# Two heads in four of the output projection as exact fp32r codes in two passes, scaled on VectorE and added by GpSimd onto the rows of x

## The chip, the cores and the metric

One Trainium2 chip, all eight of its cores. The program is the same on each; cores 0 to 3 work on the first sequence of the batch and cores 4 to 7 on the second, and each core of a group of four owns every fourth token. The metric is the device time of the slowest core, in microseconds (us). Engines are called PE (TensorE, matrix products), DVE (VectorE), ACT (ScalarE), POOL (GpSimd) and SP (SyncE, which issues the DMA transfers). PEld in the rows is the loading of PE's stationary operand.

## The reference

One transformer layer, 512 wide, on 2 x 512 tokens. All weights of the attention are 4-bit codes with one scale for each 128 input rows and output column:

```python
def _dequant(codes, scales):
    return (codes.astype(jnp.float32) - 8.0) * jnp.repeat(scales, GS, axis=0)
...
x = x + attention(layernorm(x))
x = x + ffn(layernorm(x))
...
q, k, v = (x @ _dequant(c, s) for c, s in ...)       # 32 heads for q, 8 for k and v, 128 wide each
attn = softmax(rope(q) @ rope(k).T / sqrt(128) + causal mask)
out = (attn @ v).reshape(b, s, 32 * 128) @ _dequant(o_codes, o_scales)
...
ffn = (silu(n @ gate.T) * (n @ up.T)) @ down.T       # n = rms-normalised rows with ln_w, 1792 wide inside
```

A head is 128 wide and a group of scales covers 128 input rows, so every head has exactly one scale per output column in the output projection. That is what the change uses.

## The kernel before, in words

A core has 128 tokens of its own (queries) and works out keys and values for all 512 tokens of its sequence. The attention runs over 8 groups; group g is one key/value head and its 4 query heads. In the step names `@g` is the group.

For each group: `project.K0..K3`, `Q0..Q3`, `V0..V3` multiply the four 128-row blocks of the normalised x (split in two f16 parts, `xt_hi` and `xt_lo`) by the codes as f16 integers. Each of these products goes to one of two PSUM banks and is taken from there with its scale, the first of four by ACT (`scaled`), the other three by DVE (`summed`). A bank must be emptied before PE fills it again, which ties PE's row of products to DVE and ACT. Then follow the rotary embedding (`swap` on ACT, `cosine`, `sine`, `rope_sum` on POOL for K and on DVE or POOL for Q), `scores` (four tiles of query rows, one causal tile longer each), `masked` on DVE, `exp` on ACT, `recip` on DVE, `normed` on POOL, `turn` (PE transposes the probabilities), `copy_pt` on ACT, and `values`, which multiplies by V into PSUM bank 6 (`o_bank`). `copy_o` on ACT takes this to `o_sb`.

The output projection is, before, one fp32 product for each of the 32 heads: `weigh.n@g` on DVE (L748) makes the float weights of a head out of int32 codes and scales into `o_weights`, a buffer of two groups, and `out.n@g` on PE (L946) adds the product to PSUM bank 7 (`y_bank`). `own` (L996) puts the core's own rows of x into that bank first, as a product with the identity.

When all 32 products are there, the second norm is taken from `y_bank` (`y.stats`, `y.center`, ...), and the FFN runs in 12 `unit`s on PE: the first two as fp32 products, the rest as three fp32r products on weights split into `w_hi` and `w_lo` by ACT and DVE. This last part ends the program.

Every engine runs its steps strictly in the order of a table (`PE_STEPS`, `DVE_STEPS`, `ACT_STEPS`, `POOL_STEPS`, `SP_STEPS`), and waits at each step for semaphores. A step that waits holds everything behind it on its engine. SP issues all loads from one queue; the load of the codes and the scales of group g's output projection (`load.O@g`, two transfers of 1 MB) waits until group g - 2 has been weighed, since both have two buffers.

## Time and profile before

| | |
|---|---|
| median of 3 runs | 188.0 us (187.93 to 188.23) |
| the profiled execution's own time | 189.23 us |
| span of its slowest core (core 5) | 187.4 us |
| spans of the eight cores | 183.5 to 187.4 us |
| PE busy on core 5 | 171.6 us (92%), 928 matrix products |
| DVE busy | 149.6 us (80%), 349 instructions |
| ACT busy | 104.7 us (56%) |
| POOL busy | 88.7 us (47%), 89 instructions |
| read from HBM | 42.50 MB |

A profile is of one execution, on its slowest core. The execution's own time has some 1.8 us around the span. A busy share is an average over the whole span, in which the attention takes the first three quarters and the FFN the last; what bounds the kernel has to be read stage by stage. The end of a matrix product is modelled in the trace, so the spacing of the starts tells PE's pace better than the length of one.

### The profile page before, as it was taken

What the parts mean: (1) busy time and instruction counts of PE and PEld (TensorE: products, weight loads), DVE (VectorE), ACT (ScalarE), POOL (GpSimd) and SP (SyncE); (2) the same over time, 40 slices, a digit from 0 to 9 for tenths busy, and PEclk for the clock granted to TensorE, in tenths of its full rate; (3) what the DMA queues carried; (4) which work ended last, traced back from release to release, by engine and by line L of the source; (5) the groups of instructions that cost most, each with busy time, mean ns of one, the idle gap of its engine ahead of it and who ended that gap; (6) DMA issues with size and microseconds to landing.
All of it is one profiled execution on the core that took longest, in us unless ns stands there. A gap on an engine that the chain in (4) does not pass through costs nothing. (4 is left out here: it accounts for less than half of the span.)

```text
span 187.4 us, 3076 instructions; the slowest of 8 cores (183.5 to 187.4 us)
## 1 busy us (share of the span) xinstructions
PE 171.6 (92%) x928; PEld 110.4 (59%) x928; DVE 149.6 (80%) x349; ACT 104.7 (56%) x234; POOL 88.7 (47%) x89
## 2 busy tenths in 40 slices
PE   6865586799989999999999999999999999999993
PEld 6754152276366566576466556555665547888881
DVE  1866998897999998897899988679629947888951
ACT  3244449678666883939977738363570551532600
POOL 2037997758679586785999458721310000000000
PEclk9999999999999999999999999999999998888888
DMA  5999969999992997999699896493999997000001
GB/s 171 215 304 332 315 171 295 287 274 324 355 323 72 280 315 257 299 308 311 219 315 261 295 264 191 143 247 94 302 276 317 367 343 267 2 0 0 2 0 56
DMA packets 8512, 42.96 MB, mean 229 GB/s; under 512 B 944, under 2 KB 1328, under 8 KB 4528
## 3 DMA queue, kind: packets, MB, share of 16 engines
q1 hardware_dynamic: 8496, 42.77, 74.1%
q8 instruction: 7, 0.11, 0.3%
q14 instruction: 9, 0.07, 0.1%
HBM read 42.50 MB, written 0.26 MB: 228 GB/s over the span
## 5 line engine op out<-in xcount | busy, mean ns | idle before, releaser
L446 POOL TENSOR_SCALAR probs<-probs,recips 128x128 f32<-128x128 f32 (+3 forms) x32 | 23.3, 731 | 26.9 <-DVE recips L740 25.7
L946 PE MATMUL bank<-o_weights,o_sb 128*128 128x512 f32 x64 | 31.6, 600 | 0.0
L898 PE MATMUL bank<-xt_hi,codes 128*128 128x512 f16 x60 | 22.9, 381 | 5.8 <-DVE part L719 2.1
L723 DVE SCALAR_TENSOR_TENSOR part<-bank,scales_sb,part 128x512 f32<-128x512 f32 x32 | 23.9, 746 | 4.4 <-ACT part L595 1.2
L748 DVE SCALAR_TENSOR_TENSOR o_weights<-codes_in,o_scales_sb 128x512 f32<-128x512 int32 x32 | 22.7, 729 | 3.8 <-DMA o_scales_sb<-o_scales 3.8
L624 ACT ACTIVATE swapped<-acc 64x512 f32<-64x512 f32 x32 | 20.1, 629 | 6.4 <-DVE acc L719 5.7
L403 POOL TENSOR_SCALAR codes<-codes_in 128x512 f16<-128x512 int32 (+1 forms) x17 | 21.4, 1257 | 4.5 <-DMA codes_in<-qkv_codes 3.2
L898 PE MATMUL bank<-xt_lo,codes 128*128 128x512 f16 x60 | 22.7, 379 | 0.0
L907 PE MATMUL bank<-roped 128*128 128x128 f32 (+3 forms) x64 | 22.3, 440 | 0.0
L602 ACT ACTIVATE probs<-probs,lowest 128x128 f32<-128x128 f32 (+3 forms) x32 | 17.8, 558 | 7.0 <-DVE lowest L733 6.9
L894 PE MATMUL bank<-xt_hi,codes 128*128 128x128 f16 x128 | 17.3, 219 | 3.6 <-POOL codes L403 2.9
L719 DVE SCALAR_TENSOR_TENSOR part<-bank,scales_sb,part 128x128 f32<-128x128 f32 x64 | 18.0, 342 | 2.8 <-ACT part L592 1.3
L733 DVE CUSTOM_DVE_ANT_0 probs<-bank,mask_sb 128x128 f32<-128x128 f32 (+3 forms) x32 | 15.2, 483 | 5.7 <-PE bank L907 4.6
L938 PE MATMUL bank<-pt,v_sb 128*128 128x128 f32 (+3 forms) x70 | 18.6, 411 | 0.0
L894 PEld LDWEIGHTS bank<-xt_hi,codes 128*128 128x128 f16 x128 | 12.3, 98 | 9.5 <-POOL codes L403 3.6
L610 ACT ACTIVATE pt<-bank 128x128 f32<-128x128 f32 (+3 forms) x32 | 13.3, 434 | 7.5 <-PE bank L916 7.4
L894 PE MATMUL bank<-xt_lo,codes 128*128 128x128 f16 x128 | 17.2, 219 | 0.0
L938 PEld LDWEIGHTS bank<-pt,v_sb 128*128 128x128 f32 x70 | 12.4, 190 | 7.8 <-issue 4.8
L898 PEld LDWEIGHTS bank<-xt_hi,codes 128*128 128x128 f16 x60 | 5.9, 98 | 18.7 <-DVE acc L719 3.5
L592 ACT ACTIVATE part<-bank,scales_sb 128x128 f32<-128x128 f32 x32 | 9.1, 368 | 10.6 <-PE bank L894 10.6
L946 PEld LDWEIGHTS bank<-o_weights,o_sb 128*128 128x128 f32 x64 | 11.0, 191 | 6.0 <-issue 3.6
L595 ACT ACTIVATE part<-bank,scales_sb 128x512 f32<-128x512 f32 x16 | 10.9, 682 | 6.0 <-PE bank L898 4.7
(99 smaller groups left out, 351.1 us busy)
## 6 DMA issues: line engine op xcount, KB each, us to landing
codes_in<-qkv_codes SPq DMA_DIRECT2D x8, 1024.0 KB, 11.0
codes_in<-o_codes SPq DMA_DIRECT2D x8, 1024.0 KB, 7.2
o_scales_sb<-o_scales SPq DMA_DIRECT2D x8, 1024.0 KB, 10.2
codes_in<-qkv_codes SPq DMA_DIRECT2D x16, 256.0 KB, 10.2
codes_in<-down_w SPq DMA_DIRECT2D x1, 3584.0 KB, 18.0
gate<-gate_w SPq DMA_DIRECT2D x3, 1024.0 KB, 13.3
up<-up_w SPq DMA_DIRECT2D x3, 1024.0 KB, 15.3
up<-x SPq DMA_DIRECT2D x4, 256.0 KB, 3.7
```

The lines of the kernel that those rows point to most:

```text
L403: last = ops.tensor_scalar(dst, src, -8.0, 1.0, ALU.add, ALU.mult)
L446: last = ops.tensor_scalar(p, p, by, 1.0, ALU.mult, ALU.mult)
L602: nc.scalar.activation(p, p, ACT.Exp, bias=lowest[:, nn:nn + 1], scale=-1.0, accum_out=sums[:, nn:nn + 1]).then_inc(p_exp, 1)
L624: nc.scalar.activation(swapped[to, w], acc[of, w], ACT.Copy).then_inc(swap_done[w], 1)
L719: last = nc.vector.scalar_tensor_tensor(out=head_of(dst, h), in0=head_of(src[:], h), scalar=by, in1=head_of(so_far, h), op0=ALU.mult, op1= ...
L723: last = nc.vector.scalar_tensor_tensor(out=dst, in0=src[:], scalar=by, in1=so_far, op0=ALU.mult, op1=ALU.add)
L748: nc.vector.scalar_tensor_tensor(out=o_weights[:, g % 2, n], in0=codes_in[:, g % 2, O_AT + n * HID:O_AT + (n + 1) * HID], scalar=-8.0, in1 ...
L894: last = nc.tensor.matmul(to, wq[:, h, kb], own, start=xx is xt_hi, stop=xx is xt_lo)
L898: last = nc.tensor.matmul(dst[:], wk[:, kb], xx[:, kb], start=xx is xt_hi, stop=xx is xt_lo)
L907: nc.tensor.matmul(s_bank[nn % 2][:, 0:seen(n)], roped[:, g % 2, Q, n * P:(n + 1) * P], roped[:, g % 2, K, 0:seen(n)], start=True, stop=Tr ...
L938: last = nc.tensor.matmul(to[:, u:end], v_sb[:, t], pt[:, t, u:end], start=t == 0, stop=t == end - 1)
L946: nc.tensor.matmul(y_bank[:], o_sb[:, g % 2, n * OWN:(n + 1) * OWN], o_weights[:, g % 2, n], start=False, stop=nn == NH - 1).then_inc(out_ ...
```

## The change

In groups 0 to 6 the heads 2 and 3 (`EXACT = 2`) are no longer weighed. Their codes minus 8 are small integers, which ACT turns into fp32r (`exact@g`, 128x1024). The heads' attention output is split into a high and a low fp32r part: `o_hi@g` on ACT and `o_lo@g` on DVE, both read from `o_bank`. PE multiplies codes by both parts (`exact_out.n@g`, two fp32r passes) into `o_bank` itself, since the values are out of it by then. DVE multiplies the 128x512 product by the head's scales (`scale_exact.n@g`), and POOL adds it to `own`, the core's rows of x (`to_own.n@g`). `own` therefore joins `y_bank` late, after all 14 of these additions. Group 7 and the heads 0 and 1 of every group stay as they were. `o_weights` becomes a ring of 6 heads. The five tables of steps are new throughout.

```diff
+EXACT = 2
+SCALED = HPG - EXACT
+WEIGHTS = 6
+EXACT_GROUPS = 7
...
 POOL_STEPS = in_order("""
...
-    normed.3@5 cosine.K@7 sine.K@7 rope_sum.K@7 normed.0@6 normed.1@6 normed.2@6 cosine.Q@7 normed.3@6 normed.0@7
-    normed.1@7 normed.2@7 normed.3@7""")
...
+    to_own.0@5 to_own.1@5 normed.2@7 normed.1@7 normed.3@7 to_own.0@6 to_own.1@6""")
...
 def load_codes(g, w):
     if w == O:
-        after(sp, o_weighed, HPG * (g - 1))
+        after(sp, o_weighed, out_at(g - 1, 0))
+        after(sp, exact_set, min(g - 1, EXACT_GROUPS))
...
     if w == O:
+        after(sp, exact_scaled, exact_at(g - 1))
         sp.dma_start(o_scales[:, g % 2], o_scale_dram[g]).then_inc(o_scale_in[g % 2], 16)
...
+def add_to_own(g, n):
+    i = EXACT * g + n
+    pool.wait_ge(exact_scaled, i + 1)
...
+    nc.gpsimd.tensor_tensor(own[:], own[:], scaled_o[:, i % 2], ALU.add).then_inc(own_added, 1)
...
+def high_o(g):
+    act.wait_ge(pv_done, g + 1)
+    nc.scalar.activation(o_hi[:].rearrange("p (h t c) -> p t h c", h=EXACT, c=OWN_T),
+                         all_heads(o_bank[:])[:, :, SCALED:], ACT.Copy).then_inc(o_hi_set, 1)
+
+def exact_codes(g):
+    act.wait_ge(code_in[O][g % 2], 16 * (g // 2 + 1))
+    after(act, exact_done, exact_at(g - 1))
+    nc.scalar.activation(o_exact[:, g % 2], codes_in[:, g % 2, O_AT + SCALED * HID:O_AT + HPG * HID],
+                         ACT.Copy, bias=-8.0).then_inc(exact_set, 1)
...
+def low_o(g):
+    dve.wait_ge(o_hi_set, g + 1)
+    dve.wait_ge(o_set, g + 1)
...
+    nc.vector.tensor_tensor(to, all_heads(o_bank[:])[:, :, SCALED:], of, ALU.subtract).then_inc(o_lo_set, 1)
+
+def scale_exact(g, n):
+    i = EXACT * g + n
+    dve.wait_ge(exact_done, i + 1)
+    dve.wait_ge(o_scale_in[g % 2], 16 * (g // 2 + 1))
+    after(dve, own_added, i - 1)
+    at = slice((SCALED + n) * HID, (SCALED + n + 1) * HID)
+    nc.vector.tensor_tensor(scaled_o[:, i % 2], o_bank[:], o_scales[0:OWN, g % 2, at],
+                            ALU.mult).then_inc(exact_scaled, 1)
...
 def values(g, half):
...
     after(pe, o_set, g)
+    after(pe, exact_scaled, exact_at(g))
...
+def exact_out(g, n):
+    i = EXACT * g + n
+    if n == 0:
+        pe.wait_ge(exact_set, g + 1)
+        pe.wait_ge(o_lo_set, g + 1)
+    else:
+        pe.wait_ge(exact_scaled, i)
...
+    nc.tensor.matmul(o_bank[:], o_hi[:, at], codes_of, start=True, stop=False)
+    nc.tensor.matmul(o_bank[:], o_lo[:, at], codes_of, start=False, stop=True).then_inc(exact_done, 1)
...
-    pe.wait_ge(own_in, 16)
-    nc.tensor.matmul(y_bank[:], ident[:], own[:], start=True, stop=False)
+    pe.wait_ge(own_added, EXACT * EXACT_GROUPS)
+    nc.tensor.matmul(y_bank[:], ident[:], own[:], start=False, stop=False)
```

Two places in the order of the instructions. The first is PE at the end of the attention, from the values of group 6 to the values of group 7. `pt,v_sb` is `values`, `ident,acc` and `ident,probs` are transposes, `o_weights,o_sb` is `out`. Before:

```order
L938 MATMUL bank6<-pt,v_sb 128x128
L924 MATMUL bank3<-ident,acc 128x128 x4
L946 MATMUL bank7<-o_weights,o_sb 128x512 x2
L916 MATMUL bank3<-ident,probs 128x128 x2
L916 MATMUL bank2<-ident,probs 128x128 x3
```

Now, where the products with `o_exact` are `exact_out`:

```order
L1015 MATMUL bank6<-pt,v_sb 128x128
L1023 MATMUL bank7<-o_weights,o_sb 128x512
L1000 MATMUL bank3<-ident,acc 128x128 x4
L1023 MATMUL bank7<-o_weights,o_sb 128x512
L1035 MATMUL bank6<-o_exact,o_hi 128x512
L1036 MATMUL bank6<-o_exact,o_lo 128x512
L992 MATMUL bank3<-ident,probs 128x128 x2
L992 MATMUL bank2<-ident,probs 128x128 x3
L1023 MATMUL bank7<-o_weights,o_sb 128x512
L1035 MATMUL bank6<-o_exact,o_hi 128x512
L1036 MATMUL bank6<-o_exact,o_lo 128x512
```

Behind the values of a group now stand its two exact products, each of two passes into bank 6, with other work between the two. The second place is DVE around the projections of group 7, from the last K product (the `acc` row) on. Before, where `o_weights` rows are `weigh` and `probs,lowest` rows are `masked`:

```order
L723 SCALAR_TENSOR_TENSOR acc<-bank1,scales_sb,part 128x512
L748 SCALAR_TENSOR_TENSOR o_weights<-codes_in,o_scales_sb 128x512
L733 ISA probs,lowest<-bank5,mask_sb 128x256
L733 ISA lowest 128x1
L733 ISA probs,lowest<-bank4,mask_sb 128x384
L733 ISA lowest 128x1
L748 SCALAR_TENSOR_TENSOR o_weights<-codes_in,o_scales_sb 128x512
L719 SCALAR_TENSOR_TENSOR part<-bank1,scales_sb,part 128x4x32 x4
L719 SCALAR_TENSOR_TENSOR part<-bank0,scales_sb,part 128x4x32 x4
```

Now, where `scaled_o` rows are `scale_exact`:

```order
L778 SCALAR_TENSOR_TENSOR acc<-bank1,scales_sb,part 128x512
L803 SCALAR_TENSOR_TENSOR o_weights<-codes_in,o_scales_sb 128x512
L821 TENSOR_TENSOR scaled_o<-bank6,o_scales_sb 128x512
L788 ISA probs,lowest<-bank4,mask_sb 128x128
L788 ISA lowest 128x1
L795 RECIPROCAL recips<-sums 128x1
L774 SCALAR_TENSOR_TENSOR part<-bank1,scales_sb,part 128x4x32 x4
L774 SCALAR_TENSOR_TENSOR part<-bank0,scales_sb,part 128x4x32 x4
L821 TENSOR_TENSOR scaled_o<-bank6,o_scales_sb 128x512
```

Two scalings, which read a PSUM bank and wait for PE, stand in the place of weighings, which read only SBUF.

## Rows read from the trace of the kernel before

**Rows 1.** Two of the cores: span and mean granted clock of PE.

```profile
core 3: 186.4 us, clock 0.982
...
core 5: 187.4 us, clock 0.965
```

**Rows 2.** Windows: stretch; busy us, (count) of PE, PEld, DVE, ACT, POOL; clock; DMA.

```profile
60.00:70.00 10.00, 10.00 (x61) 5.77 (x60) 9.68 (x27) 7.85 (x22) 7.26 (x7) 1.00 0.97 291
...
100.00:110.00 10.00, 10.00 (x45) 5.68 (x44) 9.33 (x25) 7.27 (x18) 6.91 (x7) 1.00 0.91 283
...
160.00:170.00 10.00, 10.00 (x44) 8.37 (x43) 8.28 (x8) 4.63 (x5) 0.00 (x0) 0.81 0.00 1
```

**Rows 3.** The chain that ended last: start, us, what.

```profile
119.21 2.16 PE bank L938 x8
...
126.17 0.43 PE bank L898 x2
...
127.47 0.44 PE bank L916 x4
...
129.62 1.50 PE bank L907 x4
...
140.44 4.29 PE bank L946 x10
...
155.29 6.30 PE bank L1044 x24
```

**Rows 4.** Timeline of PE, start and us: the first product of groups 1, 4, 7.

```profile
22.49 0.38 PE L898 MATMUL bank<-xt_hi,codes 128*128 128x512 f16 x1
...
60.30 0.38 PE L898 MATMUL bank<-xt_hi,codes 128*128 128x512 f16 x1
...
103.64 0.38 PE L898 MATMUL bank<-xt_hi,codes 128*128 128x512 f16 x1
```

**Rows 5.** Timeline of DVE, start and us, around 60 us.

```profile
59.40 0.75 DVE L723 SCALAR_TENSOR_TENSOR part<-bank,scales_sb,part 128x512 f32<-128x512 f32 x1
60.07 0.41 DVE L733 CUSTOM_DVE_ANT_0 probs<-bank,mask_sb 128x256 f32<-128x256 f32 x1
...
60.89 0.69 DVE L435 TENSOR_TENSOR swapped<-swapped,rope_q_sb 128x512 f32<-128x512 f32 x1
61.49 0.74 DVE L723 SCALAR_TENSOR_TENSOR acc<-bank,scales_sb,part 128x512 f32<-128x512 f32 x1
62.16 0.68 DVE L748 SCALAR_TENSOR_TENSOR o_weights<-codes_in,o_scales_sb 128x512 f32<-128x512 int32 x1
62.76 0.15 DVE L740 RECIPROCAL recips<-sums 128x1 f32<-128x1 f32 x1
...
67.31 1.13 DVE L719 SCALAR_TENSOR_TENSOR part<-bank,scales_sb,part 128x128 f32<-128x128 f32 x4 [0.17 <-PE bank L894]
```

**Rows 6.** Groups by form: the nearest to the new operations; busy us, mean ns.

```profile
L467 POOL TENSOR_TENSOR roped<-roped,swapped 128x512 f32<-128x512 f32 x8 | 10.7, 1342 | 0.6
...
L476 ACT ACTIVATE w_hi<-codes_in 128x1024 fp32r<-128x1024 f32 x1 | 1.1, 1053 | 0.0
...
L844 DVE TENSOR_TENSOR result<-bank,y 128x512 f32<-128x512 f32 x1 | 0.7, 691 | 3.9 <-PE bank L1044 3.9
...
L757 DVE TENSOR_TENSOR ht_lo<-bank,ht_hi 128x256 fp32r<-128x256 f32 x1 | 0.4, 412 | 0.0
...
L637 ACT ACTIVATE ht_hi<-bank 128x256 fp32r<-128x256 f32 x1 | 0.4, 384 | 2.0 <-PE bank L1052 2.0
```

**Rows 7.** Timelines of POOL and DVE: two operations on SBUF that overlap.

```profile
94.24 1.27 POOL L467 TENSOR_TENSOR roped<-roped,swapped 128x512 f32<-128x512 f32 x1
...
95.03 1.02 DVE L435 TENSOR_TENSOR swapped<-swapped,rope_q_sb 128x512 f32<-128x512 f32 x1
```

**Rows 8.** Timelines of SP and DVE: group 7's output scales, issue and first use.

```profile
129.47 0.43 SPq L518 DMA_DIRECT2D o_scales_sb<-o_scales  x1
...
139.42 1.90 DVE L748 SCALAR_TENSOR_TENSOR o_weights<-codes_in,o_scales_sb 128x512 f32<-128x512 int32 x3 [3.85 <-DMA o_scales_sb<-o_scales]
```

More of the change, by code:

```diff
@@ L171 @@
[L171 to L173 removed]
+    project.K0@1 project.K1@1 project.K2@1 turn_v@0 project.K3@1 project.Q0@1 project.Q1@1 project.Q2@1 scores.0@0
+    scores.1@0 project.Q3@1 scores.2@0 project.V0@1 project.V1@1 project.V2@1 scores.3@0 project.V3@1 turn.0@0
@@ new lines @@
+    turn.1@0 project.K0@2 project.K1@2 project.K2@2 project.K3@2 project.Q0@2 turn.2@0 project.Q1@2 project.Q2@2
+    scores.0@1 scores.1@1 turn.3@0 project.Q3@2 turn_v@1 project.V0@2 project.V1@2 project.V2@2 values.1@0
+    project.V3@2 project.K0@3 scores.2@1 turn.0@1 project.K1@3 project.K2@3 scores.3@1 project.K3@3 project.Q0@3
+    exact_out.0@0 scores.0@2 project.Q1@3 turn.1@1 project.Q2@3 scores.1@2 turn.2@1 project.Q3@3 out.0@0 project.V0@3
+    project.V1@3 project.V2@3 scores.2@2 project.V3@3 turn_v@2 project.K0@4 turn.3@1 project.K1@4 project.K2@4
@@ new lines @@
+    turn.0@2 exact_out.1@0 project.K3@4 project.Q0@4 scores.3@2 project.Q1@4 project.Q2@4 values.1@1 project.Q3@4
+    out.1@0 scores.0@3 project.V0@4 turn.1@2 turn.2@2 exact_out.0@1 project.V1@4 project.V2@4 turn_v@3 scores.1@3
+    exact_out.1@1 project.V3@4 project.K0@5 turn.3@2 scores.2@3 project.K1@5 project.K2@5 values.1@2 project.K3@5
+    project.Q0@5 scores.3@3 project.Q1@5 turn.0@3 exact_out.0@2 project.Q2@5 turn.1@3 scores.0@4 project.Q3@5 out.0@1
+    project.V0@5 turn.2@3 out.1@1 project.V1@5 project.V2@5 turn_v@4 scores.1@4 project.V3@5 exact_out.1@2
@@ new lines @@
+    project.K0@6 scores.2@4 project.K1@6 project.K2@6 turn.3@3 scores.3@4 project.K3@6 turn.0@4 project.Q0@6
+    values.1@3 project.Q1@6 project.Q2@6 out.0@2 turn.1@4 turn.2@4 project.Q3@6 out.1@2 project.V0@6 exact_out.0@3
+    scores.0@5 turn_v@5 scores.1@5 project.V1@6 project.V2@6 scores.2@5 out.0@3 turn.3@4 project.V3@6 exact_out.1@3
+    project.K0@7 turn.0@5 scores.3@5 project.K1@7 project.K2@7 values.1@4 project.K3@7 project.Q0@7 out.1@3 scores.0@6
+    exact_out.0@4 turn.1@5 turn.2@5 project.Q1@7 project.Q2@7 scores.1@6 exact_out.1@4 out.0@4 turn.3@5 project.Q3@7
@@ new lines @@
+    project.V0@7 turn_v@6 scores.2@6 turn.0@6 project.V1@7 values.1@5 scores.3@6 out.1@4 exact_out.0@5 project.V2@7
+    turn.1@6 scores.0@7 scores.1@7 turn.2@6 project.V3@7 exact_out.1@5 turn.3@6 scores.2@7 scores.3@7 turn.0@7
+    values.1@6 out.0@5 turn_v@7 out.1@5 exact_out.0@6 turn.1@7 turn.2@7 out.0@6 exact_out.1@6 turn.3@7 out.1@6
+    values.0@7 values.1@7 own@0 out.0@7 out.1@7 out.2@7 out.3@7 warm.z@6 warm.z@5 warm.z@4 warm.z@0 warm.z@1 warm.z@7
+    warm.z@2 warm.z@3 z.turn@0 unit.0@0 unit.1@0 unit.2@0 turn_h.0@0 unit.3@0 unit.4@0 unit.5@0 turn_h.1@0 unit.6@0
@@ L337, in turn_of, with by_weights, out_at, exact_at @@
             return turn_of_v(g) + 1 + n
+        def by_weights(g):
+            return SCALED if g < EXACT_GROUPS else HPG
+        def out_at(g, n):
+            return sum(by_weights(i) for i in range(max(g, 0))) + n
+        def exact_at(g):
+            return EXACT * min(max(g, 0), EXACT_GROUPS)
         def pv_part(g, half):
@@ L667, in emit @@
                 shared(act, nc.scalar, name, at, g)
+                if name == "o_hi":
+                    high_o(g)
+                if name == "exact":
+                    exact_codes(g)
                 if name == "copy_o" and has_part(g, int(at)):
```

176 lines of the change are left out of this document (93 added, 83 removed).

## The prediction

> **What bounds the kernel now.** I read the cores first. Core 5 is the slowest at 187.4 us, core 3 stands at 186.4 us with hardly any loss of clock, so two different cores lie within 1 us at the end [rows 1]. I work on core 5 and say at the end what core 3 does to the answer.
>
> The windows come next. From 60 us on PE is busy without a break, DVE over 9 us in 10, ACT and POOL about 7 to 8 in 10 [rows 2]. A busy share cannot tell PE from DVE here, since both are full. So I cut the attention into four stretches and compare what each engine has to do in a stretch with what the stretch took.
>
> The work comes from the tables of steps times a pace. PE: a product of K or V (two passes of 512 columns) 0.43, a Q product with as many columns the same, 0.45 with its eight pieces, a transpose 0.11, values 2.16 a group, a tile of scores 0.215 for each 128 columns, and an fp32 `out` 0.86 (five in 4.29) [rows 3]. DVE, from one start to the next: 0.67 for a product of K or V, and with the wait on the sum before it about 0.72; 1.10 for a Q product; 0.60 to 0.61 for `sine`, `rope_sum` and `weigh`; 0.3 to 0.7 for a mask [rows 5].
>
> Stretch A runs from the first product of group 1 (22.49) to that of group 4 (60.30), 37.8 us [rows 4]. PE's work is 29.6, DVE's 36.0: DVE sets it. Stretch B, groups 4 to 6 up to 103.64, took 43.3; the sums are PE 41.9 and DVE 40.8, and taking the larger of the two group by group (13.45, 14.23, 15.5) 43.2. Stretch C, from there to the end of the last scores at 131.12 (129.62 + 1.50), took 27.5; PE has 26.8, DVE only 18.1. Stretch D, from there to the last `out` at 144.73 (140.44 + 4.29), took 13.6, and PE's work is 13.6 [rows 3, 4]. So the larger of PE and DVE explains every stretch: the sums make 119.6 us and the trace 122.2, which leaves 2.7 for waits (1.8 in A, 0.2 in B, 0.7 in C).
>
> **The change, part by part.** *PE.* An fp32r pass of 512 columns took 6.30 / 24 = 0.2625 us where the clock granted was 0.81 of the full 2.4 GHz [rows 2, 3], so 0.213 at full clock, which is what the attention has. Two passes are 0.43 against 0.86. Over 14 heads PE loses 6.0 us of work. `own` is one product as before, only later.
>
> *DVE.* 14 weighings at 0.61 go. 14 scalings come; the same form, one operand in PSUM and one in SBUF, is the last sum, 0.691 busy against 0.68 for a weighing in the timeline, and I take 0.64 from start to start [rows 5, 6]. 7 `o_lo` come, of the form of the 256-column `ht_lo`, 0.41 [rows 6]. Together +3.4 us. So PE gets lighter and DVE heavier, and where DVE sets the pace the change costs.
>
> *ACT.* 7 conversions of 1,024 codes at 1.05 and 7 `o_hi` at 0.38; `copy_o` gets shorter by 0.2 [rows 6]. That is 1.2 us a group of some 14, and takes ACT from 7.3 to 7.9 in 10 to about 8.3: hidden in a queue that still has gaps, but any of these steps that waits holds `scaled`, `exp` and `copy_pt` behind it.
>
> *POOL.* 14 additions at 1.34 [rows 6], 18.8 us, from 7 in 10 to about 9. `normed`, `rope_sum` and the code conversions stand behind them. Hidden while POOL stays below full.
>
> *The sums again, with the new tables.* A: DVE has 3 weighings, one scaling and one `o_lo` where it had 5 weighings, and one mask and two rope steps move on to B; 34.1 for 36.0, PE 27.9. Gain 1.9. B: DVE 43.1, PE 41.9, group by group the larger (14.44, 13.67, 15.61) 43.7 for 43.2: loss 0.5. C: PE had 11 `out`s there and has 3 and 4 exact products: 21.65 for 26.8, DVE 19.05, so PE still sets it. Gain 5.2. D: 9 `out`s before; 8, two exact products and `own` now: 14.4 for 13.6. Loss 0.9. The FFN keeps its work and its bound, PE. Sum: -1.9 + 0.5 - 5.2 + 0.9 = -5.7.
>
> *New waits.* I keep the 2.7 us of waits. DVE gets 21 steps that wait for PE, ACT or POOL in the place of 14 that mostly had their data, seven more; a short wait is 0.17 [rows 5], and with the part that falls in C, where DVE has room, I charge 0.1 each, 0.7. Bounds: nothing if the order hides them all, and 21 x 0.17 = 3.6 if none.
>
> *Three chains that could surface.* (1) The output scales. Before, `weigh` at 139.42 ended a DVE wait of 3.85 us for group 7's scales, issued at 129.47: 10 us to land [rows 8], and the last `out`s start at 140.44, just behind. Now the issue waits for the second scaling of group 5. From that exact product to `out.0@7` PE has 13.3 us of work; less the scaling (about 0.75) and a weighing, 11.8 us to land. It no longer has 3 MB of FFN weights issued right behind it, only 1 MB. Behind it on SP stand only that last FFN chunk and the down weights. I count nothing; 15 us to land would cost 3. (2) `own` on PE waits for all 14 additions. Between the last exact product and `own` PE has 3.5 us (a transpose 0.44, an `out` 0.86, values 2.16); scaling and addition take 0.1 + 0.64 + 0.1 + 1.34 = 2.2. Hidden by 1.3 us. (3) Bank 6 serves values and exact products in turn, so values of a group wait for the second scaling of the group before. The shortest distance on PE is 2.05 us in group 6, against 0.75 if DVE comes at once.
>
> *The port.* `sine` took 1.02 us beside 0.69 when it started 0.79 us into a POOL sum: 0.33 lost [rows 5, 7]. A DVE step with both inputs in SBUF waits for POOL here, and 14 more POOL sums are coming. But 14 of the 48 such DVE steps go, since a scaling reads PSUM; I set the two against each other and count nothing.
>
> By the Trainium skill, page "SBUF — State Buffer", section "Who interferes with whom", a DVE instruction with two SBUF inputs contends with a GpSimd instruction that reads SBUF, and whichever issues first holds the shared pair for the whole instruction. The overlap of `sine` and the POOL sum agrees in kind; its 0.33 us is less than the 0.48 that were left of the POOL sum, so the trace shows less than full blocking. It speaks against this change, and is a rival below.
>
> **Sum.** -5.7 + 0.7 = -5.0, which I shade to -4.9 for the 0.1 us that the first FFN steps of DVE may be late. The profiled execution's 189.23 us would become 184.3. The median of the runs is 188.0, 1.2 below it, so 183.1 us there. Core 3, with its clock almost whole, would move by the same amount or more if its scales came late too; the slowest core stays one of the two kinds.
>
> **The rivals.** *In-order queues eat half.* DVE, ACT and POOL at 8 to 9 in 10 each, one waiting on the next. For it: A already loses 1.8 us over its sum in the same condition [rows 4]. Against: B, with both at the limit, loses 0.2. Price: the 3.6 us of unhidden waits in the place of 0.7, so -2.0: 186.0 us.
>
> *The port.* 34 DVE steps with two SBUF inputs are left in some 100 us, and 18.8 us of POOL sums: about 6 starts fall into one, each waiting for half of 1.34 us on average, 4.3 us if no weighing that goes is set against it. Then 187.4 us.
>
> *Slower: the hand-over of bank 6.* Each of the 7 groups passes values, `o_hi`, `o_lo`, product, scaling, product, scaling through one bank, and a scaling also waits for POOL's addition two before. If DVE reaches the second scaling behind a Q product (1.10) and an addition that is late by its own 1.34, values start 1.1 to 1.3 us late beyond the slack of the close groups. It decides from 0.7 us a group on (4.9 / 7); at 1.0 a group it is +2.1: 190.1 us. Against it: in five of the seven groups the distance on PE is over 2.2 us.
>
> *The passes are not cheaper.* If two fp32r passes behind fp32 products cost 0.86, PE saves nothing and DVE's 3.4 us and `own` stay: 188 to 190 us. The 24 passes in a row speak against it.
>
> **How the numbers follow.** The forecast 183.1 us (its own range 180.8 to 185.0) has 0.62. It reaches below because core 3's kind may be slowest and gain more, if its output scales come in time. Queues eat half: 0.20. The port: 0.06. Bank 6: 0.09. Passes: 0.03. For 8 in 10 the range goes from 180.8 to 187.0, which takes in the forecast and the queues. A change within 0.2% (0.4 us) is about what a measurement of this kernel can't tell from none; the port's case and the edge of the queues give it 0.05. Slower is bank 6 and most of the passes, with a part of the port's case: 0.11. Faster 0.84.
>
> **What would show it.** Right: PE's exact passes start 0.21 us apart; the first product of group 4 comes at about 58.5, that of group 7 at about 102.5, the last scores end near 125, the last `out` near 140, and the FFN takes as long as before. DVE's scalings take 0.69 and `o_lo` 0.41. Wrong: PE gaps in front of values that end with a scaling (bank 6); weighings of 1 us and more (port); `scaled` or `exp` on ACT behind a conversion that waits for its codes (queues); DVE waiting for scales of group 7 with PE idle behind it; or a loss of clock in the FFN that now meets other cores.

## The result, and the profile after

The changed kernel takes 186.19 us (median of 4 runs, 186.16 to 186.36) where the kernel before takes 187.97 (187.45 to 188.23) on the same chip: ratio 0.9928, 95% interval 0.9900 to 0.9955. Beside two later groups of runs the same kernel gave 0.9856 (0.9807 to 0.9906) and 0.9845 (0.9811 to 0.9878). So it is faster, between the medians by 1.8, 2.8 and 2.4 us, and the forecast of 4.9 us was too high. In four of the runs below (early rotation, later weighing, and the first two that join them) cores 4 to 7 were at a lower granted clock throughout, so their times are not compared, and stretches behind 50 us are read on cores 0 to 3 alone.

The cores of the profiled execution; its own time is 186.22 us [rows 1]:

```profile
core 2: 184.1 us, clock 0.991
core 3: 180.2 us, clock 0.991
```

In three other executions the slowest core was core 5, 2 and 3, at 184.0 to 184.1 us each time. The time is that of the worst of eight, so I read all eight cores. I cut each core's PE timeline at the marks of the prediction: first product of group 1, of group 4, of group 7, end of the last scores, last `out`; the last row runs to the end of PE's last product. All stretch lengths below are differences of those starts and ends; in brackets the least and the most of the eight cores, in us.

```
stretch             before              forecast  after               difference to forecast
A                   38.1 (37.6-39.0)    35.9      38.3 (37.0-40.4)    +2.4
   first third      12.2 (11.7-13.4)              13.5 (12.2-15.3)
   other two        25.9 (25.6-26.1)              24.9 (24.6-25.7)
B                   43.3 (43.3-43.4)    43.9      44.7 (44.7-44.9)    +0.8
   last third       15.3                          16.75
C                   27.5 (27.5)         22.3      22.7 (22.2-23.5)    +0.4
D                   13.7 (13.6-14.0)    14.4      14.5 (14.5)          +0.1
last out to end     36.8 (35.6-39.5)    as before 35.55 (35.5-35.6)
```

Forecast here is the sum of work plus the waits kept (1.8 in A, 0.2 in B, 0.7 in C); the 0.7 us of new waits that the prediction charged stand in no stretch. B and D repeat to 0.2 us on every core, A and C do not. The 39.1 and 39.5 us from the last `out` to the end, on cores 4 and 5 before, went with a granted clock of 0.81; no core shows it here. So in these two executions the slowest core before was slow at the end, and the slowest after is slow at the start.

Core 3 has the shortest A. Its windows are the three thirds of B, then C and D (columns as in [rows 2]):

```profile
60.05:74.04 13.99, 13.75 (x87) 8.18 (x86) 13.63 (x38) 11.02 (x26) 13.65 (x14) 1.00 0.96 322
74.04:88.01 13.97, 13.97 (x88) 8.64 (x86) 13.14 (x37) 12.11 (x28) 12.28 (x12) 1.00 0.89 300
88.01:104.74 16.73, 16.00 (x95) 10.17 (x95) 16.35 (x44) 12.88 (x32) 14.70 (x15) 1.00 0.84 277
104.74:126.98 22.24, 22.24 (x123) 14.45 (x123) 20.09 (x59) 16.93 (x42) 19.57 (x19) 1.00 0.85 272
126.98:141.52 14.54, 14.54 (x60) 8.80 (x60) 12.09 (x20) 8.31 (x16) 7.58 (x7) 1.00 0.64 238
```

DVE is busy 43.1 of the 44.7 us of B, POOL 40.6; in C and D PE alone is full. On DVE and ScalarE the new operations cost what [rows 5, 6] said; POOL's additions took 1.43 us on the mean for 1.34. Groups by form on core 3:

```profile
L605 POOL TENSOR_TENSOR own<-own,scaled_o 128x512 f32<-128x512 f32 x14 | 20.0, 1427 | 1.9 <-DVE scaled_o L821 1.6
L803 DVE SCALAR_TENSOR_TENSOR o_weights<-codes_in,o_scales_sb 128x512 f32<-128x512 int32 x18 | 15.5, 874 | 0.0
L821 DVE TENSOR_TENSOR scaled_o<-bank,o_scales_sb 128x512 f32<-128x512 f32 x14 | 9.6, 685 | 3.2 <-PE bank L1036 2.3 <-POOL own L605 0.9
L682 ACT ACTIVATE o_exact<-codes_in 128x1024 fp32r<-128x1024 int32 x7 | 7.4, 1050 | 1.7 <-DMA codes_in<-o_codes 1.6
...
L813 DVE TENSOR_TENSOR o_lo<-bank,o_hi 128x256 fp32r<-128x256 f32 x7 | 2.9, 414 | 0.3 <-ACT o_hi L676 0.3
```

The row furthest out of line is that of the weighings: 874 ns on the mean, against 0.68 us in [rows 5]. The worst of them, in the timelines of POOL, DVE and PE on core 3 (L459 is `sine`):

```profile
87.44 1.27 POOL L459 TENSOR_TENSOR swapped<-swapped,rope_k_sb 128x512 f32<-128x512 f32 x1
...
87.56 1.71 DVE L803 SCALAR_TENSOR_TENSOR o_weights<-codes_in,o_scales_sb 128x512 f32<-128x512 int32 x1
89.19 0.74 DVE L778 SCALAR_TENSOR_TENSOR acc<-bank,scales_sb,part 128x512 f32<-128x512 f32 x1
...
89.99 0.39 PE L974 MATMUL bank<-xt_hi,codes 128*128 128x512 f16 x1 [0.73 <-DVE acc L778]
```

The weighing starts 0.12 us behind a POOL step, lasts 1.03 us too long, and PE waits for the sum behind it. This wait falls into the last third of B, the one that grew.

The start on POOL, before (core 5, L467 is group 0's `rope_sum` of K) and after (core 3, L491 the same):

```profile
21.00 1.27 POOL L467 TENSOR_TENSOR roped<-roped,swapped 128x512 f32<-128x512 f32 x1
```

```profile
20.45 1.90 POOL L427 TENSOR_SCALAR codes<-codes_in 128x2048 f16<-128x2048 int32 x1 [3.09 <-DMA codes_in<-qkv_codes]
22.91 1.26 POOL L484 TENSOR_TENSOR roped<-acc,rope_k_sb 128x512 f32<-128x512 f32 x1 [0.57 <-DMA rope_q_sb<-rope_q]
...
27.28 1.67 POOL L491 TENSOR_TENSOR roped<-roped,swapped 128x512 f32<-128x512 f32 x1
```

Before, K of group 0 was rotated at 22.1 to 23.6 us on the eight cores; now at 27.8 to 29.9, because POOL first waits 3.09 us for group 1's Q codes and converts them. The change moved that conversion ahead of the rotation, and the rope tables behind the Q codes.

On core 2 the same start went on: PE waited 1.02 us for the conversion of group 1's V codes on ScalarE, then 0.98 for ScalarE again, and then ran at a lower clock. Windows of core 2:

```profile
25.00:30.00 5.00, 3.64 (x38) 2.52 (x39) 3.95 (x12) 2.61 (x6) 4.84 (x4) 1.00 0.93 282
30.00:35.00 5.00, 3.00 (x13) 1.35 (x11) 3.72 (x16) 4.00 (x10) 4.15 (x4) 0.91 1.00 331
35.00:40.00 5.00, 4.51 (x14) 1.48 (x13) 2.93 (x8) 3.53 (x9) 2.94 (x3) 0.75 0.58 226
```

And in C core 2 shows a third thing: SP issues two FFN loads, then group 5's output codes, and ScalarE waits for these with `copy_o`, `o_hi` and `copy_v` behind it. All eight cores have this wait, of 1.6 to 3.4 us; on cores 1, 3 and 4 it cost PE nothing (C is 22.2).

```profile
93.81 1.10 SPq L548 DMA_DIRECT2D gate<-gate_w  x1
94.95 0.88 SPq L548 DMA_DIRECT2D up<-up_w  x1
104.06 0.33 SPq L541 DMA_DIRECT2D codes_in<-o_codes  x1
...
112.76 1.06 ACT L682 ACTIVATE o_exact<-codes_in 128x1024 fp32r<-128x1024 int32 x1 [3.21 <-DMA codes_in<-o_codes]
...
114.96 0.47 PE L1035 MATMUL bank<-o_exact,o_hi 128*128 128x512 f32 x1 [0.59 <-DVE o_lo L813]
```

### The profile page after: what moved, and what is told of

The parts are those of the page before. It is cut to its first block, busy times and chain, and to the rows that moved or that the text cites. A ratio compares the mean times of both kernels' runs of the same rounds, so it can differ in the third digit from the quotient of the medians.

```text
span 184.1 us, 3152 instructions; the slowest of 8 cores (179.8 to 184.1 us)
## 1 busy us (share of the span) xinstructions
PE 164.3 (89%) x928; PEld 106.5 (58%) x928; DVE 154.7 (84%) x356; ACT 112.6 (61%) x248; POOL 106.4 (58%) x103
## 4 chain that ended last, share of the span: by engine, by line
PE 47%; DMA 12%; DVE 8%; issue 4%; POOL 3%; ACT 0%; DVEq 0%; ACTq 0%
PE bank L1135 11%; DMA codes_in<-qkv_codes 7%; PE bank L1023 6%; PE bank L1015 6%; DMA codes_in<-o_codes 5%; PE bank L983 4%; PE bank L1108 4%; PE bank L974 4%; PE bank L992 3%; PE bank L970 3%; POOL codes L427 2%; PE bank L1035 1%; PE bank L1036 1%; DVE w_lo L508 1%; DVE part L778 1%
## 5 line engine op out<-in xcount | busy, mean ns | idle before, releaser
L470 POOL TENSOR_SCALAR probs<-probs,recips 128x128 f32<-128x128 f32 (+3 forms) x32 | 20.6, 649 | 12.5 <-DVE recips L795 12.2
L427 POOL TENSOR_SCALAR codes<-codes_in 128x512 f16<-128x512 int32 (+1 forms) x17 | 20.7, 1220 | 9.0 <-DMA codes_in<-qkv_codes 6.6
L983 PE MATMUL bank<-roped 128*128 128x128 f32 (+3 forms) x64 | 23.4, 457 | 0.1
L974 PE MATMUL bank<-xt_lo,codes 128*128 128x512 f16 x60 | 23.2, 387 | 0.0
L605 POOL TENSOR_TENSOR own<-own,scaled_o 128x512 f32<-128x512 f32 x14 | 20.0, 1426 | 1.9 <-DVE scaled_o L821 1.6
L1023 PE MATMUL bank<-o_weights,o_sb 128*128 128x512 f32 x36 | 18.2, 602 | 0.0
L970 PEld LDWEIGHTS bank<-xt_hi,codes 128*128 128x128 f16 x128 | 12.3, 98 | 8.0 <-issue 3.1
L1015 PEld LDWEIGHTS bank<-pt,v_sb 128*128 128x128 f32 x70 | 12.3, 190 | 7.4 <-issue 4.4
L788 DVE CUSTOM_DVE_ANT_0 probs<-bank,mask_sb 128x128 f32<-128x128 f32 (+3 forms) x32 | 15.2, 480 | 1.4 <-PE bank L983 1.0
L803 DVE SCALAR_TENSOR_TENSOR o_weights<-codes_in,o_scales_sb 128x512 f32<-128x512 int32 x18 | 15.8, 889 | 0.0
## 6 DMA issues: line engine op xcount, KB each, us to landing
up<-up_w SPq DMA_DIRECT2D x3, 1024.0 KB, 13.5
```

The source lines that it names most:

```text
L427: last = ops.tensor_scalar(dst, src, -8.0, 1.0, ALU.add, ALU.mult)
L470: last = ops.tensor_scalar(p, p, by, 1.0, ALU.mult, ALU.mult)
L605: nc.gpsimd.tensor_tensor(own[:], own[:], scaled_o[:, i % 2], ALU.add).then_inc(own_added, 1)
L970: last = nc.tensor.matmul(to, wq[:, h, kb], own, start=xx is xt_hi, stop=xx is xt_lo)
L974: last = nc.tensor.matmul(dst[:], wk[:, kb], xx[:, kb], start=xx is xt_hi, stop=xx is xt_lo)
L983: nc.tensor.matmul(s_bank[nn % 2][:, 0:seen(n)], roped[:, g % 2, Q, n * P:(n + 1) * P], roped[:, g % 2, K, 0:seen(n)], start=True, stop=Tr ...
```

## The experiments

In all of them only one or a few steps of the order tables move, unless said.

**Group 1's V codes loaded earlier.**

```diff
-  load.Q@1 load_small.rope_k@0 load_small.rope_q@0 load.K@4 load_small.own@0 load_small.mask@0 load.Q@2 load.K@3 load.V@1
+  load.Q@1 load_small.rope_k@0 load_small.rope_q@0 load.V@1 load.K@4 load_small.own@0 load_small.mask@0 load.Q@2 load.K@3
```

> The load of group 1's V codes is issued ahead of that of group 4's K codes, at about 13 us instead of 19 to 24. Theory (late codes): the changed kernel lost its gain in the first third of stretch A, where the cores took 12.25 to 15.33 us (mean 13.5) from the first product of group 1 to that of group 2, because ScalarE waited for these codes, PE behind it, and on some cores the clock granted to PE then fell. Then no core waits for these codes any more, the first third is 12 to 13 us on every core, the mean over the cores of stretch A goes from 38.3 to about 37, and the slowest core, and with it the time, loses 1 to 2.5 us (184 to 185). Rival (stretch A is longer than its sum because of DVE's own waits, on ScalarE and PE, wherever the codes are): the wait for the codes goes, but stretch A stays at 38 on the mean and the time at 186.2 +/- 0.3.

184.8 us, ratio 0.9800 (0.9758 to 0.9841). No core's ScalarE waits for these codes any more, yet the first third stayed at 13.0 to 14.9 us, mean 13.7. The theory of the V codes fell: another wait, PE for POOL's rotation of group 0 (1.1 to 1.2 us on five cores), stood right behind. The time's interval does not part this run from the changed kernel's two later ones.

**Additions on 32 of 512 columns.**

```diff
-                nc.gpsimd.tensor_tensor(own[:], own[:], scaled_o[:, i % 2], ALU.add).then_inc(own_added, 1)
+                nc.gpsimd.tensor_tensor(own[:, 0:SHORT], own[:, 0:SHORT], scaled_o[:, i % 2, 0:SHORT], ALU.add).then_inc(own_added, 1)
```

> POOL adds 32 of the 512 columns of each scaled product, so 15 of 16 columns of the exact heads' products are left out of the output; DVE, PE and ScalarE do as before. Theory (the additions cost stretch B its length, by the port that DVE's two-input steps share with POOL, or by POOL's full queue): stretch B goes from 44.7 us back to 43.3 to 43.9, the weighings from a mean of 0.88 us to 0.70 to 0.75, and the time falls by about 1 us. Rival (stretch B is DVE's own work, which is now 43.1 us busy in it): B stays at 44.5 or more and the time within 0.4 us of 186.2.

B is 43.85 us on all eight cores, the forecast's 43.9; 184.62 us, 0.9788 (0.9742 to 0.9834), an interval that meets those of the changed kernel's later runs. The mean of the five weighings in B fell only from 1.03 to 0.86, but the long one is gone, since POOL's `sine` now comes earlier against it (POOL, then DVE, core 2):

```profile
85.39 1.27 POOL L460 TENSOR_TENSOR swapped<-swapped,rope_k_sb 128x512 f32<-128x512 f32 x1
...
86.52 0.69 DVE L804 SCALAR_TENSOR_TENSOR o_weights<-codes_in,o_scales_sb 128x512 f32<-128x512 int32 x1
```

**Fillings for additions.** Two fillings of 600 columns stand for each addition, since one of 1,280 had no room in SBUF.

```diff
-                nc.gpsimd.tensor_tensor(own[:], own[:], scaled_o[:, i % 2], ALU.add).then_inc(own_added, 1)
+                nc.gpsimd.memset(filler[:], 0.0).then_inc(filled, 1)
+                pool.wait_ge(filled, i + 1)
+                nc.gpsimd.memset(filler[:], 0.0).then_inc(own_added, 1)
```

> In the place of each addition POOL fills 600 columns of a tile of its own with zeros twice, the second filling after the first: about 0.65 us each by the 0.42 us for 384 columns at the start of the trace, 1.4 us with the wait between. The products of the exact heads are left out of the output. POOL's queue is held as long as by the additions, but nothing is read from SBUF. With additions of 32 columns stretch B was 43.85 us on every core, with the full ones 44.7. Theory port (POOL reading SBUF holds up DVE's steps with two SBUF inputs): B is 43.7 to 44.0, with weighings as short as with the short additions. Theory queue (POOL's other steps come late): B stays at 44.5 or more. If both have a part, B lies between, and the part above 43.85 is the queue's.

B is 45.25 on every core; 185.97 us, 0.9876 (0.9814 to 0.9939). That is the outcome named for the queue theory (44.5 or more), and above the changed kernel's own 44.7. With POOL's queue held, other POOL steps that read SBUF start just ahead of weighings again: on core 5 `sine` at 88.09 and the weighing at 88.24, 1.67 us long, in the last third (16.70), and one of 1.77 in the first third (14.66). Against the short additions these two are 0.98 and 0.51 longer, and their thirds 0.87 and 0.52. The fillings themselves held nothing up: steps with two SBUF inputs that overlapped one, as at 99.28 below, took 0.68.

```profile
88.09 1.27 POOL L462 TENSOR_TENSOR swapped<-swapped,rope_k_sb 128x512 f32<-128x512 f32 x1
...
98.91 0.60 POOL L610 MEMSET filler<- 128x600 f32 x1
...
88.24 1.67 DVE L808 SCALAR_TENSOR_TENSOR o_weights<-codes_in,o_scales_sb 128x512 f32<-128x512 int32 x1
...
99.28 0.68 DVE L494 TENSOR_TENSOR roped<-roped,swapped 128x512 f32<-128x512 f32 x1
```

So the two theories were not the alternatives that I had made of them. The additions lengthen B through POOL's queue, by the moments at which it lets POOL's other steps start, and the price is then paid at the port.

**One weighing later.**

```diff
-  summed.V2@5 weigh.1@2 summed.V3@5 scale_exact.1@2 masked.1@4 summed.K1@6 recip.0@4
+  summed.V2@5 summed.V3@5 scale_exact.1@2 masked.1@4 summed.K1@6 weigh.1@2 recip.0@4
```

> One of DVE's 18 weighings, the second of group 2, moves five DVE steps later, from 87.6 to about 89.3 us; the additions on POOL stay whole. In the changed kernel it starts 0.12 us after POOL's sine of group 5's K and takes 1.71 us for 0.68; with short additions POOL is earlier there, the same weighing takes 0.69, and stretch B is 0.87 us shorter. Theory port by chance of phase (a DVE step with two SBUF inputs that starts behind a POOL step that reads SBUF waits until that ends; the additions cost B only because they shift POOL's sine onto this weighing): the last third of B falls from 16.75 to 15.7 to 16.0 us, B to 43.7 to 44.0, on every core, with the additions in place, and the time by about 0.9 us. Rival (POOL's queue, 92 % busy in B, sets its length with full additions): the last third stays at 16.5 or more.

On cores 0 to 3 the last third is 16.1 and B 44.04 to 44.07, with whole additions: 0.66 us back by one step moved, a little less than expected. On core 0 POOL's `sine` (87.62 to 88.89) has ended when the weighing starts:

```profile
90.56 0.68 DVE L803 SCALAR_TENSOR_TENSOR o_weights<-codes_in,o_scales_sb 128x512 f32<-128x512 int32 x1
```

C, however, was 22.7, 24.1, 26.9 and 27.2 us on these four cores. The next loads of output codes wait for that very weighing on SP; I come back to it.

**The start in the order of before.** SP up to `load.O@1` and POOL up to `convert.K@4` as before, and:

```diff
-  scaled.K0@0 scaled.Q0@0 scaled.V0@0 swap.Q@0 scaled.K0@1 swap.K@0 scaled.Q0@1
+  scaled.K0@0 scaled.Q0@0 swap.K@0 scaled.V0@0 swap.Q@0 scaled.K0@1 scaled.Q0@1
```

> The loads up to those of group 4 and POOL's steps up to the conversion of group 4's K codes stand in the order of the kernel before, and ScalarE swaps the halves of K in group 0 one step earlier, as before; all else is the changed kernel. With the V codes alone moved, the first third of stretch A stayed at 13.0 to 14.9 us, and PE waited 1.2 us for POOL's rotation of group 0, which stands behind the conversion of group 1's Q codes (POOL idle up to 3.1 us for these). Theory (the new order of the start costs the first third its 1.2 us, by POOL waiting for Q codes ahead of group 0's rotation): the first third falls to 11.7 to 12.5 us on cores whose clock stays full, its mean from 13.5 to 12.3, and the time falls by 1 to 2 us. Rival (the scalings and the heavier queues in the rest of stretch A need the new order): the first third falls, but the other two thirds rise from 12.4 and 12.5 to the 12.7 and 13.2 of before, and the time stays within 0.4 us of 186.

205.23 us, 1.0892 (1.0838 to 1.0947): A 51.1, B 51.6 on the mean. Waits of core 4 from 15 to 62 us:

```profile
POOL roped L484 <- issue: 8.2, 2, 4.9
POOL probs L470 <- DVE recips L795: 7.3, 4, 5.1
...
PE bank L992 <- POOL probs L470: 4.3, 2, 2.5
```

The edit was too wide. It also moved POOL's conversions for groups 2 to 4, and in these rows POOL, DVE and PE wait for one another; which step begins it is not shown. The first third itself was 14.3 us. The run says nothing on the start. A second run had it and one step more, and says as little on the start:

```diff
-  exp.2@5 exact@5 copy_o.1@4 o_hi@4 copy_v@5 copy_pt.0@5 scaled.Q0@7 exp.3@5 exp.0@6
+  exp.2@5 copy_o.1@4 o_hi@4 copy_v@5 copy_pt.0@5 scaled.Q0@7 exp.3@5 exact@5 exp.0@6
```

> As the run with the start in the order of before, and in addition ScalarE converts group 5's exact codes one mask of scores later, behind the last exponential of group 5 (about 3 us later than in the changed kernel). Theory: no core waits for these codes and none has its scaling of V in group 7 held up, so stretch C is 22.2 us on every core (22.2 to 23.5 in the changed kernel, 22.5 on all when the conversion came 5 us later), and the time is 0 to 0.5 us below the run with the start alone. Rival: C stays at 22.5 or more, and the two runs have the same time.

204.55 us; C was 22.6 to 22.7 on every core, where it was 22.2 to 23.2 without, mean 22.4: what the waits cost is saved and the later place costs more.

**Group 0's rotation ahead of the Q codes.**

```diff
-  load.V@0 load.K@2 load.K@1 load.Q@1 load_small.rope_k@0 load_small.rope_q@0 load.K@4 load_small.own@0 load_small.mask@0
-  load.Q@2 load.K@3 load.V@1 load.Q@3 load.V@2 load.O@0 load.V@4
+  load.V@0 load.K@1 load_small.rope_k@0 load_small.rope_q@0 load.Q@1 load.V@1 load_small.mask@0 load.K@2
+  load.Q@2 load.K@3 load.V@2 load.Q@3 load.K@4 load.O@0 load_small.own@0 load.V@4
-  convert.K@1 convert.K@2 convert.Q@1 cosine.K@0 cosine.Q@0 sine.K@0 rope_sum.K@0 cosine.K@1
+  convert.K@1 cosine.K@0 sine.K@0 rope_sum.K@0 convert.Q@1 cosine.Q@0 convert.K@2 cosine.K@1
-  scaled.V0@0 swap.Q@0 scaled.K0@1 swap.K@0
+  scaled.V0@0 swap.K@0 swap.Q@0 scaled.K0@1
```

> Only the order up to group 0's rotation changes: the cosine and sine tables are loaded ahead of group 1's Q codes, the V codes behind these, the mask and group 2's K codes behind them, group 4's K codes later; POOL rotates K of group 0 before it converts group 1's Q codes, and ScalarE swaps that K two steps earlier. POOL's conversions for later groups and all that follows keep the changed kernel's order (the run with the whole start in the order of before moved those too, and the stretches from 36 us on came apart from the orders of the other engines). Theory (group 0's K is rotated at 27.8 to 30.0 us in the changed kernel, at 22.1 to 23.6 before, since POOL waits about 3 us for Q codes ahead of it, and the first scores and all behind them come late): the rotation ends by 24 to 25 us, the first third of stretch A is 11.7 to 12.6 us on cores whose clock stays full, its mean falls from 13.5 to about 12.2, the other two thirds stay at 12.3 and 12.3, and the time falls by 1.5 to 3 us below the changed kernel, whose slowest core is the one with the longest first third. Rival (the Q codes, now behind 640 KB of tables, come too late for PE): the first third stays at 13 us or more.

The rotation ends at 22.8 to 24.5 us (POOL, core 0):

```profile
22.12 1.27 POOL L491 TENSOR_TENSOR roped<-roped,swapped 128x512 f32<-128x512 f32 x1
23.47 2.23 POOL L427 TENSOR_SCALAR codes<-codes_in 128x2048 f16<-128x2048 int32 x1
```

The first third is 12.2 to 12.6 us on all eight cores, mean 12.4 against 13.5, and the second third stays at 12.3 (the last one too on cores 0 to 3). This is shown: the order of the start cost a core 1.1 us on the mean, and the unlucky one 3, the lower clock included. The edit also loads group 1's V codes earlier and the mask, group 4's K codes and `own` elsewhere. The V codes alone had left the mean at 13.7, so they are not enough; whether the rotation would be enough without them is not shown.

**The exact codes of group 5.** First the conversion itself later on ScalarE:

```diff
-  scaled.K0@7 exp.2@5 exact@5 copy_o.1@4 o_hi@4 copy_v@5 copy_pt.0@5 scaled.Q0@7 exp.3@5 exp.0@6 copy_pt.1@5 swap.K@7
+  scaled.K0@7 exp.2@5 copy_o.1@4 o_hi@4 copy_v@5 copy_pt.0@5 scaled.Q0@7 exp.3@5 exp.0@6 copy_pt.1@5 swap.K@7 exact@5
```

> ScalarE converts the exact codes of group 5 some 5 us later in its order, behind the second half of the swap of K in group 7, so that it no longer waits for codes that were issued about 104 and land 8.7 us later. Theory (late codes of the output projection make three of eight cores lose 1 us in stretch C): C is 22.2 us on every core (22.2 to 23.5 now), the mean over the cores falls by 0.5, and the time by 0 to 0.7 (185.5 to 186.2), since the slowest core is mostly one that lost time in stretch A as well. Rival (the delay only moves on, to the exact products of group 5 or to stretch D): C or D grows by as much and the time stays at 186.2 or rises.

C was 22.5 on every core: the wait is gone, but the cores that had lost nothing by it lost 0.3. The time, 185.6 us, 0.9838 (0.9787 to 0.9890), is that of the changed kernel; it tells little of C, since the first third, which this edit does not touch, came out at 14.4 on the mean. Then the load instead:

```diff
-  load.O@3 load_ffn@2 load.O@4 load_ffn@1 load.O@5
+  load.O@3 load_ffn@2 load_ffn@1 load.O@4 load.O@5
```

> The changed kernel with one load moved: the second 2 MB of FFN weights are issued behind the first, at about 80 us, ahead of the output projection's codes of group 4 and not between those of groups 4 and 5. From 85 to 95 us the DMA engines are only about half busy, from 95 to 125 us full. Theory (the exact codes of group 5 come late because these 2 MB stand ahead of them in the queue; ScalarE waits for them up to 3.2 us, up to 5.7 us in the runs with shorter stretches A and B, and PE loses 0 to 5 us in stretch C by core): no core waits for them, C is 22.2 us on every core, its mean falls by 0.3 to 0.5 from 22.5 to 22.7, and the time by 0 to 0.5 us against the changed kernel. Rival (the memory is what is full, and the codes come late wherever the weights stand): the wait stays, or group 4's codes come late in its place, and C stays above 22.5 on some cores.

C is 22.2 on all eight cores; six do not wait for these codes at all, the worst 1.3 us. So the place of these 2 MB in the queue decides, and the rival, that the codes come late wherever the weights stand, is refuted. But the edit also moves their traffic: on core 4 the DMA engines' busy share from 85 to 95 us goes from 0.68 to 0.98, and from 105 to 115 from 0.91 to 0.75. Whether the order or the fuller stretch made the codes late, this run does not part. The time, 185.67 us, 0.9870 (0.9833 to 0.9906), is that of the changed kernel (185.87 beside it), since the slowest core still is the one with the longest first third, 14.8 us.

**The parts together.** The edits of early rotation and later weighing in one kernel; first read on cores 0 to 3, where A was 37.1, B 44.04 and C 24.6 to 28.4 us, then again:

> The early rotation and the later weighing together. If both theories hold they add up, since they act in different stretches: stretch A about 36.8, B 43.8, and the time 2.5 to 4 us below the changed kernel on this chip, 4 to 6 us below the kernel before; that is the forecast's 4.9. If the early rotation shifts POOL's steps against DVE's in B, the gain of the second edit does not repeat here: B is at 44.5 or more.

> The first two parts without the third, once more, since all cores of one die were at a lower clock in the earlier run and the length of stretch C on the other die (24.6 to 28.4 us) may have come from that. If C is 23 us and more on several cores here as well, the gain of A and B is given back to the wait for group 5's exact codes, and the time is 183.5 to 185.5; if C is 22.2 to 23.3 as in the changed kernel, the time is 182 to 184.

A is 37.3, B 44.04, as the parts had it, and the time is 188.36 us, 1.0016 (0.9989 to 1.0042): all of the change's gain is gone. C is 23.2 to 28.8, mean 25.75; ScalarE waits 3.1 to 6.5 us for group 5's exact codes on every core (1.3 to 4.0 in the changed kernel beside it). Part of the longest C is the clock: on cores 3, 4 and 7 (27.8 to 28.8 us) PE stood still for 2.8 to 3.7 us behind this step and was then granted 0.50 for 3.4 to 6.8 us; the other five (23.2 to 26.3) kept 1.00. On core 4:

```profile
92.76 0.33 SPq L541 DMA_DIRECT2D codes_in<-o_codes  x1
...
102.38 0.33 SPq L541 DMA_DIRECT2D codes_in<-o_codes  x1
...
113.23 1.06 ACT L682 ACTIVATE o_exact<-codes_in 128x1024 fp32r<-128x1024 int32 x1 [5.57 <-DMA codes_in<-o_codes]
```

The load at 92.76 waits on SP for the weighing that I moved (91.38 in the changed kernel on the same core), the FFN weights go behind it, and group 5's codes land 10.9 us after their issue, at a time when ScalarE wants them earlier. Converting three steps later did not cure it (C 22.9 to 24.3 on cores 0 to 3):

```diff
-  exp.2@5 exact@5 copy_o.1@4 o_hi@4 copy_v@5 copy_pt.0@5
+  exp.2@5 copy_o.1@4 o_hi@4 copy_v@5 exact@5 copy_pt.0@5
```

> As the run with early rotation and later weighing, and ScalarE converts group 5's exact codes three short steps later (behind the copy of group 5's V), so that the copies for group 4's output do not stand behind a wait for these codes. If the wait for these codes, 0 to 3.2 us on single cores, makes stretch C differ by core (22.2 to 23.5), C is 22.2 to 22.4 us on every core and the time 0 to 0.6 us below the run without this edit. If any later place of the conversion costs what the two later places tried did (22.5 to 22.7 on every core), C is there and the time the same or 0.3 us longer.

With the edit of the early FFN weights added to the two, the three parts hold together:

> Early rotation of group 0's K, later weighing, and early FFN weights together. By the runs of the parts stretch A is 37.1 us on every core (38.3 on the mean in the changed kernel), B 44.04 (44.7), and C 22.2 if the third part holds, so that a core ends 2.2 us earlier on the mean and the slowest 3 to 4 us earlier: the time is 181.5 to 183.5 us where the changed kernel has 185.6 to 186.2, 2.5 to 3.5 % below the kernel before. If C grows again as A and B get shorter (23 to 28 us on single cores in the disturbed runs of the first two parts), the time stays at 184 or more.

183.17 us, 0.9725 (0.9700 to 0.9750), where the changed kernel beside it has 185.87, 0.9845 (0.9811 to 0.9878): by these ratios 1.2% below it and 5.2 us below the kernel before, the best of all runs. A is 37.4 (36.7 to 38.1), B 44.07, C 22.43, D 14.64; the slowest core is at 181.1 us. On core 4 again, group 5's load and step:

```profile
101.74 0.33 SPq L541 DMA_DIRECT2D codes_in<-o_codes  x1
...
106.97 1.06 ACT L682 ACTIVATE o_exact<-codes_in 128x1024 fp32r<-128x1024 int32 x1
```

Issued 0.6 us earlier, converted 6.3 us earlier, without a wait. On four of the other cores ScalarE still waits for these codes, 0.4 to 1.3 us.

The changed kernel itself ran in two groups as a base:

> The changed kernel as it is, on the same chip as the other runs of this group, for their comparison. If the first third of stretch A differs from run to run by what the codes' landing does, the slowest core is again one with 14 us or more there, and it is another core than core 2; stretches B, C without the wait for codes, and D repeat to 0.1 us.

185.56 and 185.87 us. The slowest core, or one of the two slowest, had 15.2 us in the first third both times, and it was core 1, then core 4; B was 44.7 to 45.2, and D 14.5 on 12 of 16 cores.

## Why the prediction was right or wrong

It was right that the kernel gets faster, and wrong on the size: 1.8 us for 4.9, outside its own range (180.8 to 185.0) and inside the wide one.

*Right: PE's saving where PE sets the pace.* C: 27.5 to 22.2 on the cores where the late codes cost PE nothing, the forecast's gain of 5.2. D: 14.54 for 14.4, so `own` was hidden and the output scales of group 7 too. The second exact pass and the product of group 7 behind it start 0.23 us apart on core 3, close to the 0.21. (The sign as it was put, the two exact passes 0.21 apart, cannot be read: the first pass's recorded start falls into the product before it, and the two stand 0.31 to 0.64 apart.)

```profile
104.51 0.39 PE L1036 MATMUL bank<-o_exact,o_lo 128*128 128x512 f32 x1
104.74 0.39 PE L974 MATMUL bank<-xt_hi,codes 128*128 128x512 f16 x1
```

The new operations of DVE and ScalarE came at 0.685, 0.414 and 1.05 us for 0.69, 0.41 and 1.05. The step after the last `out` kept its length. No PE gap in front of values ended with a scaling: the hand-over of bank 6 was no limit.

*Failed first: the waits of A.* "I keep the 2.7 us of waits", 1.8 of them in A. A's work was 34.1 us and it took 38.3: 4.2 of waits. By thirds the sums of DVE are 10.3, 12.6 and 11.2; the first third has 3.2 of waits (before 1.9), the others 1.1 (before 0.2). The working costed the heads' operations and three chains at the end, but not the part of the change that reorders the start, and "of a step that is moved, each queue that it is moved past" was the question to ask: POOL's conversion of Q codes went ahead of a rotation, and the tables behind the codes. The run that put this back, with the V codes earlier beside it, took 1.1 us of it away, and the spread with it.

*Failed second: the port, "count nothing".* B took 44.73 for a sum of 43.7 with 0.2 of waits; with short additions, 43.85, the sum was right, though five weighings still lost 0.9 us there. I had set 14 weighings that go against 14 additions that come. It is not their number: the additions push other POOL steps onto the weighings that stay, and one meeting costs up to a whole POOL step. My reading of [rows 7] misled me. I took 0.33 us lost of 0.48 left as less than full blocking; it is full blocking less a fixed 0.13 to 0.15, as the rows at the end of this document show. The rival "port" had the right mechanism and over four times its price.

*Failed third, smaller: C's late codes.* A sign named for the queues rival, ScalarE behind a conversion that waits for its codes, is what happened on every core; it cost C 0.4 us on the mean and 1.3 on the worst.

*The rivals.* "In-order queues eat half" named 186.0 us, and the time was 186.2. Its price was a short wait at each of 21 new steps, though, and the loss sat in three places: one conversion on POOL, one weighing, one conversion on ScalarE. Two of the three are an in-order queue waiting for codes, so it was the best of my cases, and 0.20 was too little for it; that its number came within 0.2 us is luck.

*The slowest core.* I moved the slowest core's time by one core's sum. But each of the two kernels has its time from the worst of eight, before by a clock at the end on two cores of the profiled execution, after by the first third, in three profiled executions on three different cores. The sum over A to D went from 122.6 to 120.3 on the mean of the cores, 2.3 us.

*The kernel with all three placements* is at the forecast's time, 183.17 for 183.1: the terms of the sum that hold for the work were right, and the orders around it had to be made to fit. Its A still has 3.3 us of waits where 1.8 were forecast, and its sum over A to D is 118.5 on the mean, 4.1 below the kernel before where 5.0 were forecast; so part of the agreement is luck.

## What to carry to other kernels

A change that brings new order tables is two changes: cost its first stretch, where loads are scarce and queues wait for codes, as carefully as the operations. Read all cores where the time is the slowest one's, and look for the stretch that differs by core: here it was one that waited for loads, or one in which the granted clock fell. After each gain look at what the faster engines now ask for earlier; here 1.7 us gained ahead of C were more than lost in C until one load was moved.
